# First group's score rows placed by 0/1 matmuls instead of a DRAM round trip, with the set-up work re-ordered around it

## The edit

The first group's rows no longer go through DRAM. Six float32r matmuls with 0/1 matrices (built by GpSimd from the identity) put the two parts of tile 0 on their partitions in PSUM; ScalarE and VectorE copy them into `kx` and `qx`. For this the clearing of `qx` is one GpSimd memset at the start of the kernel, that of `kx` rows falls away, and VectorE clears the 0/1 matrices first of all. Only tile 0 is rotated by VectorE, tiles 1 to 5 by GpSimd, which also adds the bias of V after a ScalarE copy. The first maxima stand directly behind the placed rows, and TensorE's other work (rest of tile 2, V, modulation rows, all of the second batch element) is cut into 14 pieces, one behind each maximum. VectorE normalises the second batch element after the first two maxima, and no longer clears the output bank.

```diff
...
-        PROJ_BANK = [4, 5, 3, 6, 4, 5]
-        ROT_BANK = [7, 2, 0, 7, 6, 4]
-        ROWS_BANK = [1, 7]
+        PROJ_BANK = [4, 5, 4, 6, 4, 5]
+        ROT_BANK = [7, 5, 7, 7, 6, 4]
+        ROWS_BANK = [5, 7]
+        PLACE_BANK = [1, 7, 0]
...
+        place = nc.alloc_sbuf_tensor_at("sb_place", [P, PAIRS + 1, PARTS, P], F32, offset=experts_at)
+        parts_0 = nc.alloc_sbuf_tensor_at("sb_parts_0", [P, PARTS, T], F32, offset=experts_at + 4 * CHUNK)
+        cos_part = wbuf[:, 2 * CHUNK:2 * CHUNK + T]
+        k_ones = wbuf[:, 3 * CHUNK:3 * CHUNK + 1]
+        v_words = [w[:, 0:TB * HKV * HD] for w in b0_words[0]]
+        tile_words, tile_parts = b0_words + b1_words, [parts_0[:]] + b0_parts[1:] + b1_parts
...
-            sp.wait_ge(consts, 2)
-            sp.wait_ge(rows_clear, 1)
             for a in range(PARTS):
                 sp.wait_ge(split_by_dve, a + 1)
-                if a == PARTS - 1:
-                    sp.dma_start(q_rows(0, 0, G), q_parts(0, 0, G)).then_inc(q0_written, 16)
                 sp.dma_start(k_rows(0)[:, a], copies(tile_parts[0][0:Q_ROW, a, :])).then_inc(kx_written, 16)
-            sp.wait_ge(q0_written, 16)
-            for h in range(HALVES):
-                sp.dma_start(qx[BASE[h]:BASE[h] + ROWS, 0, :, :],
-                             qx_dram[0:G].rearrange("(i h) r t -> h r i t", h=HALVES)[h]).then_inc(qk_in[0], 16)
-            sp.wait_ge(kx_written, 16 * PARTS)
-            for h in range(HALVES):
-                sp.dma_start(kx[BASE[h]:BASE[h] + ROWS, 0, :], kx_dram[0]).then_inc(qk_in[0], 16)
             sp.dma_start(q_rows(0, G, Q_ENDS[0]), q_parts(0, G, Q_ENDS[0])).then_inc(q1_written, 16)
-            sp.wait_ge(split_by_dve, 2 * PARTS)
-            sp.dma_start(q_rows(0, Q_ENDS[0], Q_ENDS[1]), q_parts(0, Q_ENDS[0], Q_ENDS[1])).then_inc(qx_written, 16)
...
-            pool.wait_ge(consts, 2)
-            for h in range(HALVES):
-                nc.gpsimd.memset(kx[BASE[h] + ZERO_ROW:BASE[h] + SHIFT_ROW].rearrange("p a b -> p (a b)"),
-                                 0.0).then_inc(rows_clear, 1)
-                pool.wait_ge(rows_clear, h + 1)
+            nc.gpsimd.memset(qx[:, 1:].rearrange("p a b c -> p (a b c)"), 0.0).then_inc(rows_clear, 1)
+            pool.wait_ge(ident_done, 1)
+            pool.wait_ge(place_clear, 1)
+            for a in range(PARTS):
+                for i in range(PAIRS + 1):
+                    lo = Q_ROW + i * HALVES * HD
+                    source = ident[:, lo:lo + HALVES * HD].rearrange("p (h d) -> p h d", h=HALVES) if i < PAIRS else \
+                        ident[:, 0:HD].unsqueeze(1).to_broadcast([P, HALVES, HD])
+                    to = place[:, i, a, :].rearrange("p (h z) -> p h z", h=HALVES)[:, :, 0:ROWS].rearrange(
+                        "p h (d x y) -> p h d x y", x=PARTS, y=PARTS)
+                    for z in range(PARTS):
+                        nc.gpsimd.tensor_copy((to[:, :, :, z, a] if i < PAIRS else to[:, :, :, a, z]).bitcast(F32R),
+                                              source).then_inc(place_done, 1)
             for b in range(B):
                 ts = slice(b * TB, (b + 1) * TB)
                 pool.wait_ge(var_done, b + 1)
                 nc.gpsimd.tensor_tensor(rstd[:, ts], rstd[:, ts], minus_half[:, ts],
                                         ALU.pow).then_inc(rstd_done, 1)
                 pool.wait_ge(rstd_done, b + 1)
-                nc.gpsimd.memset(qx[BASE[b] + ZERO_ROW:BASE[b] + SHIFT_ROW].rearrange("p a b c -> p (a b c)"),
-                                 0.0).then_inc(rows_clear, 1)
-                pool.wait_ge(rows_clear, HALVES + b + 1)
...
+            def save_v(b):
+
+                pool.wait_ge(v_copied, b + 1)
+                dst = v_cols[:, b * HKV:(b + 1) * HKV, :, 0:HD]
+                for k in range(TB):
+                    nc.gpsimd.tensor_tensor(
+                        dst[:, :, k, :],
+                        v_words[b][:, k * HKV * HD:(k + 1) * HKV * HD].rearrange("p (h d) -> p h d", h=HKV),
+                        bv_sb[:].rearrange("p (h d) -> p h d", h=HKV), ALU.add).then_inc(vx_done, 1)
+
+            pool.wait_ge(consts, 3)
+            pool.wait_ge(vo_bias_in, 32)
             pool.wait_ge(rope_in, 48)
-            for n in range(2, 6):
+            for n in range(1, 6):
+                if n in (2, 4):
+                    save_v(n // 2 - 1)
                 r = TILE_ROWS[n]
                 biased_w, turned_w = (w[0:r, :] for w in tile_words[n])
                 hi, lo = (tile_parts[n][0:r, a, :] for a in range(PARTS))
-                pool.wait_ge(rot_copied, n - 1)
+                pool.wait_ge(rot_copied, n)
...
+            def copy_v(b):
+
+                act.wait_ge(v_proj_done, b + 1)
+                act.wait_ge(split_by_dve, PARTS)
+                nc.scalar.copy(v_words[b], bank[V_BANK[b]][:, 0:TB * HKV * HD]).then_inc(v_copied, 1)
+
             modulate(0, 1)
-            for n in range(3):
-                add_bias(n)
+            add_bias(0)
+            add_bias(1)
+            act.wait_ge(placed, 1)
+            act.wait_ge(rows_clear, 1)
+            act.wait_ge(consts, 3)
+            nc.scalar.activation(kx[:, 0, :].bitcast(F32R), bank[PLACE_BANK[PAIRS]][:], ACT.Identity,
+                                 bias=k_ones).then_inc(first_k_in, 1)
+            act.wait_ge(placed, 3)
+            nc.scalar.copy(qx[:, 0, 1, :].bitcast(F32R), bank[PLACE_BANK[1]][:]).then_inc(first_k_in, 1)
+            copy_rotated(1)
+            add_bias(2)
+            copy_v(0)
+            copy_rotated(2)
             copy_rows(0)
             copy_rows(1)
-            copy_rotated(2)
+            act.wait_ge(first_turned, 1)
+            nc.scalar.copy(shift_rows[:, 0, :], last_bank[0:PARTS * G * TB, 0:P]).then_inc(first_shift, 1)
             modulate(1, 0)
             modulate(1, 1)
             add_bias(3)
             add_bias(4)
             copy_rotated(3)
             add_bias(5)
-            act.wait_ge(first_turned, 1)
-            nc.scalar.copy(shift_rows[:, 0, :], last_bank[0:PARTS * G * TB, 0:P]).then_inc(first_shift, 1)
             copy_rotated(4)
+            copy_v(1)
             copy_rotated(5)
...
+            nc.vector.memset(place[:].rearrange("p a b c -> p (a b c)"), 0.0).then_inc(place_clear, 1)
+            link(nc.vector.memset(k_ones, 0.0))
+            for h in range(HALVES):
+                link(nc.vector.memset(k_ones[BASE[h] + ZERO_ROW:BASE[h] + BROWS], 1.0))
...
+            def rope_split():
+
+                biased_w, turned_w = tile_words[0]
+                hi, lo = (parts_0[:, a, :] for a in range(PARTS))
+                dve.wait_ge(biased, 1)
+                link(nc.vector.tensor_tensor(cos_part, biased_w, cos_sb, ALU.mult))
+                dve.wait_ge(rotated, 1)
+                nc.vector.tensor_tensor(turned_w, bank[ROT_BANK[0]][:], sin_sb, ALU.mult).then_inc(rot_read, 1)
+                dve.wait_ge(rot_read, 1)
+                link(nc.vector.tensor_tensor(turned_w, turned_w, cos_part, ALU.add))
+                nc.vector.tensor_copy(hi.bitcast(F32R), turned_w).then_inc(split_by_dve, 1)
+                dve.wait_ge(split_by_dve, 1)
+                nc.vector.tensor_tensor(lo.bitcast(F32R), turned_w, hi, ALU.subtract).then_inc(split_by_dve, 1)
 
             dve.wait_ge(rope_in, 48)
-            rope_split(0)
-            rope_split(1)
-            normalise(1, xn, rstd_done, xn_done)
-            save_v(0)
+            rope_split()
+            dve.wait_ge(placed, 2)
+            dve.wait_ge(rows_clear, 1)
+            nc.vector.tensor_copy(qx[:, 0, 0, :].bitcast(F32R), bank[PLACE_BANK[0]][:]).then_inc(first_q_in, 1)
...
+                if n == 0:
+                    normalise(1, xn, rstd_done, xn_done)
                 if n == TB - 1:
                     split_max(0)
-                if n == TB:
-                    save_v(1)
-
-            dve.wait_ge(rot_copied, 3)
-            nc.vector.memset(o_bank[:], 0.0).then_inc(o_clear, 1)
...
             project(0)
+            project(1, [0])
             pe.wait_ge(mod_saved, 2)
             rotate(0)
-            project(1)
-            project_v(0)
-            rotate(1)
-            project(2)
-            pe.wait_ge(wmod_rest_in, 16)
-            mod_rows(0)
+            project(1, [1])
+            project(2, [0])
+
+            def place_rows(i, a):
+
+                return nc.tensor.matmul(bank[PLACE_BANK[i]][:], place[:, i, a, :].bitcast(F32R),
+                                        parts_0[:, a, :].bitcast(F32R), start=(a == 0), stop=(a == PARTS - 1))
+
+            pe.wait_ge(place_done, PARTS * PARTS * (PAIRS + 1))
+            pe.wait_ge(hT_by_act, 1)
             pe.wait_ge(rot_read, 1)
-            mod_rows(1)
-            rotate(2)
-            transpose_x(1)
+            for a in range(PARTS):
+                pe.wait_ge(split_by_dve, a + 1)
+                for i in (PAIRS, 0, 1):
+                    last = place_rows(i, a)
```

(129 more changed lines are left out.)

## What the kernel has to compute

```python
mod = (silu(c) @ wmod).reshape(2, 6, 1, 256)          # shift, scale, gate, twice
h = layernorm(x) * (1 + ca) + sa
Q, K, V = h @ Wq.T + bq, h @ Wk.T + bk, h @ Wv.T + bv # 32 / 8 / 8 heads of 8
Q, K = rope(Q, K)                                     # x*cos + rot_half(x)*sin
w = softmax(Q @ K.T / sqrt(8))                        # each K, V head serves 4 Q heads
x = x + ga * ((w @ V) @ Wo.T + bo)
h = layernorm(x) * (1 + cb) + sb
x = x + gb * top1_moe(h, w_gate, w1, w2)              # 8 experts, capacity 128, gelu
```

## Baseline

| | |
|---|---|
| measured time, median of 3 runs | 332.65 us (329.88 to 332.71) |
| the profiled execution's own time; its span | 328.26 us; 326.5 us |
| granted TensorE clock, mean | 0.974 |
| TensorE busy | 303.2 us (93%) |
| VectorE / ScalarE / GpSimd busy | 229.2 (70%) / 165.5 (51%) / 98.1 (30%) us |
| TensorE busy, 20 to 30 us / 30 to 35 / 35 to 40 / 40 to 45 / 45 to 50 | 10.00 / 4.50 / 5.00 / 3.66 / 5.00 us |
| first transpose of x, first projection, first maximum's matmul, first exponential's matmul | 12.36, 16.83, 32.38, 51.67 us |

### Profiler output for the unedited kernel

How to read it: one execution, slowest core, us unless ns; L and a number is a source line. 1 busy time by engine, 2 the same in 40 slices (tenths; PEclk the granted TensorE clock), 3 DMA queues, 4 the chain that set the end, 5 groups by cost and what they waited for, 6 DMA issues and landing times.

```text
span 326.5 us, 4736 instructions
## 1 busy us (share of the span) xinstructions
PE 303.2 (93%) x1743; PEld 160.0 (49%) x1743; DVE 229.2 (70%) x369; ACT 165.5 (51%) x320; POOL 98.1 (30%) x100
## 2 busy tenths in 40 slices
PE   7689887999999999999999999999987799999991
PEld 4342343333334334334343343345455599999990
DVE  6845889899999989999999899724657513223321
ACT  1013314678777887887878878874510022111110
POOL 6470769438995000000000000000005743222231
PEclk9799997899999999999999999999997999999997
DMA  7707625676445743354335422401204159000100
GB/s 225 270 11 231 189 68 149 242 259 183 141 129 185 217 145 81 135 179 139 93 129 179 142 82 89 132 2 47 84 0 162 58 143 318 30 31 32 32 29 27
DMA packets 25408, 40.95 MB, mean 125 GB/s; under 512 B 3429, under 2 KB 17029, under 8 KB 25258
## 3 DMA queue, kind: packets, MB, share of 16 engines
q1 hardware_dynamic: 23098, 33.70, 32.8%
q0 software_dynamic: 2288, 6.96, 6.6%
HBM read 30.28 MB, written 10.53 MB: 125 GB/s over the span
## 4 chain that ended last, share of the span: by engine, by line
PE 82%; DVE 12%; issue 2%; ACT 2%; POOL 1%; POOLq 0%; DVEq 0%; ACTq 0%
PE bank L1114 20%; PE bank L1140 18%; PE max_pair L1103 10%; PE max_pair L1365 9%; PE bank L1380 8%; DVE sb_negmax L774 5%; PE bank L1026 2%; PE max_pair L1161 1%; PE bank L1326 1%; DVE sb_probs L720 1%; PE bank L1034 1%; PE max_pair L1188 1%; PE max_pair L1147 1%; PE max_pair L997 1%; PE bank L1042 1%
## 5 line engine op out<-in xcount | busy, mean ns | idle before, releaser
L774 DVE TENSOR_REDUCE sb_negmax<-max_pair 128x2 f32<-128x1024 f32 x128 | 150.5, 1219 | 14.7 <-PE max_pair L1103 14.6
L648 ACT ACTIVATE sb_probs<-bank 128x512 f32<-128x512 f32 x256 | 134.0, 604 | 37.0 <-PE bank L1114 36.6
L1114 PE MATMUL bank<-sb_qx,sb_kx 64*128 64x512 f32 x256 | 88.6, 473 | 0.9 <-ACT sb_probs L648 0.9
L1114 PEld LDWEIGHTS bank<-sb_qx,sb_kx 64*128 64x128 f32 x256 | 36.0, 187 | 69.6 <-ACT sb_probs L648 62.4
L1140 PE MATMUL bank<-sb_probs,sb_vx 128*18 128x512 f32 x512 | 68.3, 605 | 0.5
L1103 PE MATMUL max_pair<-sb_kx,sb_qx 62*128 62x512 f32 x256 | 57.1, 437 | 2.7 <-DVE sb_negmax L774 2.6
L525 POOL TENSOR_TENSOR sb_rstd<-sb_rstd,sb_minus_half 128x4 f32<-128x4 f32 x2 | 2.1, 1028 | 142.1 <-DVE sb_rstd L715 142.1
L1103 PEld LDWEIGHTS max_pair<-sb_kx,sb_qx 62*128 62x128 f32 x256 | 25.1, 188 | 16.8 <-DVE sb_negmax L774 9.9
L676 ACT ACTIVATE sb_late<-max_pair 128x512 f32<-128x512 f32 x16 | 9.6, 597 | 41.1 <-PE max_pair L1365 41.1
L1365 PE MATMUL max_pair<-sb_attn,sb_experts 128*128 128x128 f32 x256 | 29.8, 275 | 0.6 <-DVE sb_attn L951 0.6
L1365 PEld LDWEIGHTS max_pair<-sb_attn,sb_experts 128*128 128x128 f32 x256 | 29.5, 192 | 1.0 <-issue 0.7
(11 more groups left out here) (169 smaller groups left out, 276.3 us busy)
## 6 DMA issues: line engine op xcount, KB each, us to landing
sb_experts<-w_in SPq DMA_DIRECT2D x16, 1024.0 KB, 5.5
sb_qx<-qx_scratch SPq DMA_DIRECT2D x32, 128.0 KB, 2.3
sb_kx<-kx_scratch SPq DMA_DIRECT2D x32, 64.0 KB, 2.1
qx_scratch<-sb_experts POOLq DMA_DIRECT2D x3, 512.0 KB, 5.1
routed_scratch<-sb_experts POOLq DMA_DIRECT2D x1, 1040.0 KB, 6.8
sb_probs<-routed_scratch SPq DMA_DIRECT2D x8, 130.0 KB, 2.5
sb_x<-x_in SPq DMA_DIRECT2D x2, 512.0 KB, 4.7
sb_experts<-wmod_in SPq DMA_DIRECT2D x1, 1024.0 KB, 8.1
```

What stands on the lines that cost most here:

```text
L648: nc.scalar.activation(probs[:, j % 2, i, :], exp_bank[n % 3][:], ACT.Exp, scale=SCALE).then_inc(tile_taken, 1)
L774: nc.vector.tensor_reduce(negmax[:, g % 2, :, i, j], max_pair[n % 2][:], AX_X, ALU.max, negate=True).then_inc(slot_taken, 1)
L1114: nc.tensor.matmul(exp_bank[n % 3][:], kx[rows_h, g % SLOTS, j * P:(j + 1) * P].bitcast(F32R), qx[rows_h, g % SLOTS, i // HALVES, :].bitca ...
```

## Expected

TensorE itself, not the DRAM round trip, was taken as the limit ahead of the first exponential. Gains of 3.7 us (front) and 2.5 us (loop start) less 2.1 us lost gave about -4 us: 328.3 us, range 324.5 to 331.8 us.

## Measured

The kernel now needs 0.57% more time.

The changed kernel takes 331.19 us (median of 20 runs, 328.49 to 332.47), the kernel before, run beside it, 329.57 us (20 runs, 327.53 to 332.71). The ratio is 1.0057, with a 95% interval of 1.0037 to 1.0078: slower, by a little. The profiled execution took 330.06 us, with a span of 328.3 us.

The account below looks back on a forecast made before the run.

Parts of the forecast that it names:

- the front: Start to first projection: qx cleared before the first normalisation brings transposes some 2 us, first projection about 3.7 us earlier, clock kept.
- Bringing the first maximum forward by itself buys little: Ahead of the first exponential: TensorE is the limit, about 28 us of work, some 3 us of gaps; only the order changes.
- the placing matmuls: Ahead of the first exponential: six added TensorE matmuls that place rows, costing about 1.4 us.
- the work moved into a gap: Ahead of the first exponential: 0.9 us of TensorE work moved into a gap, subtracted from the placing matmuls' 1.4 us.
- More waits in the stretch, about 1.6 us: Ahead of the exponentials: normalisation beside GpSimd's rope tile, ScalarE's modulation behind the shift copy, last rotated copy; about 1.6 us lost.
- that rival: Before the exponentials: GpSimd's placing copies delay the reciprocal root, rope work stalls normalisation; near 334 us; slower by over 1%: 0.08.
- The loop starts without the clock's fall, 2.5 us: Loop start, 50 to 60 us: spreading pieces to the last maximum avoids TensorE's 1.65 us idle and 0.50 clock; gains 2.5 us.

## Looking back

### Why the prediction was wrong

The forecast was a sum: 3.7 us gained by earlier projections (the front), 2.5 us gained at the start of the attention loop, and 2.1 us lost ahead of the first exponential, together about 4 us faster. Measured, the kernel became 0.6% slower. The forecast gave 0.60 to faster by over 1%, 0.32 to within 1%, which is what came, and 0.08 to slower by over 1%. The 331.19 us lie inside the forecast range of 324.5 to 331.8 us, but that is luck: the forecast started from 332.65 us, the median of three runs, and in twenty runs the kernel before takes 329.57. From there the forecast saving of about 4 us would have ended near 325.5 us; the measured change went the other way, by 1.6 us.

**The main cause.** The change made the front 3.37 us earlier, and lost 4.7 us again by putting VectorE's normalisation of the second batch element beside GpSimd's first rope tile. The normalisation took 3.88 us instead of 1.4, TensorE stood idle for 2.32 us, and then ran at half clock for about 5 us. From the first maximum's matmul to the first exponential's it took 32.16 us; with the two parted it took 27.44 us, in the same way when the normalisation was moved to an earlier place and when GpSimd's first rope tile was held back until the normalisation was done. With that normalisation moved to a stretch in which GpSimd has no rope work, and nothing else changed, the kernel takes 326.05 us, 0.9878 of before (0.9817 to 0.9939); with the clash it takes 331.19 us, 1.0057 (1.0037 to 1.0078). With the clash left in and two filler matmuls put into TensorE's gap, so that the clock held, it takes 327.46 us, 0.9934 (0.9900 to 0.9968). With GpSimd's tile held back, only one of four executions gained (324.92 us; the median is 330.11), and what the others lost in the loop is told below as open.

**The front, right.** The forecast was that the first normalisation, freed of the GpSimd memset beside it, would start the projections 3.7 us earlier. They started 3.37 us earlier: the transposes began 1.99 us earlier, and they and the clock filler behind them took 0.7 us less each. Of the filler's 2.55 us the half clock had taken 0.67, and not about half as the forecast read it. The clock was not kept throughout as forecast (0.63 during the transposes). And this gain reaches the end where nothing eats it: the kernel before, with nothing but those memsets moved behind the normalisation, takes 325.37 us, 0.9866 of before, and its first exponential comes at 47.33 us instead of 51.67.

**"Bringing the first maximum forward by itself buys little", right.** It came 10.5 us earlier, and the exponentials no earlier: TensorE has all the projections to do before them in either order. From the first projection to the first exponential the old order takes 34.84 us; the new one takes 35.83 us without the clash (15.96 to 51.79). So placing by matmuls and the new order cost about 1 us here, near the 0.5 us that the sum had for the placing matmuls (1.4 us) less the work moved into a gap (0.9).

**"More waits in the stretch, about 1.6 us", the step that failed.** The sum put the normalisation beside GpSimd's rope tile, ScalarE's queue and the last rotated copy together at 1.6 us, and the clock at nothing. Taken apart, the stretch from the first projection to the first exponential reads:

| stretch from first projection to first exponential | us | difference |
|---|---|---|
| old order (16.83 to 51.67) | 34.84 | |
| new order, normalisation moved away from GpSimd's tile (15.96 to 51.79) | 35.83 | +1.0: placing and order |
| new order, GpSimd's tile held back instead (13.60 to 49.44) | 35.84 | the same |
| new order, clash, clock held by filler matmuls (13.74 to 51.97) | 38.23 | +2.4: TensorE's wait |
| as changed (13.46 to 54.01) | 40.55 | +2.3: half clock behind the wait |

In all, the stretch grew by 5.7 us where the sum had 2.1. The wait alone is larger than the whole term, and the half clock doubles it. Both could be expected from the trace of the kernel before: there a normalisation beside GpSimd took 4.64 us instead of 1.37 and left TensorE's transposes at half clock, which was used to price the front, but not the same operation at its new place, where GpSimd's rope tile runs for 6 us (22.72 to 28.70). The forecast did name a normalisation stalled by GpSimd's longer rope work as the way to a slower kernel, with a time of 334 us, and gave a slowdown of over 1% a chance of only 0.08. The other half of that rival, GpSimd's placing copies delaying the reciprocal root, did not come: the copies were done at 6.02 us, and the root waited for VectorE until 8.38.

The Trainium skill, page "SBUF — State Buffer", section "Who interferes with whom", says that VectorE's tensor_scalar can run in a mode that takes the port pair shared with GpSimd, that whoever issues first holds it for the whole instruction while the other blocks, and that tensor_reduce never contends. The trace agrees: one part of the normalisation took 1.43 us where four take 1.38 us alone, and a maximum (a tensor_reduce) took 1.23 us both beside the rope tile (at 23.83 us) and with GpSimd idle (at 43.68 us).

**"The loop starts without the clock's fall, 2.5 us", wrong in this kernel.** The forecast was that the loop, which before began with idle TensorE and a clock of 0.50, would begin without both. In the changed kernel the granted clock is 0.57 from 55 to 60 us and 0.74 from 60 to 65. From the first exponential to the second group of value matmuls it was 9.83 us before and 8.66 changed, a gain of 1.2 us. The gain forecast is there when the clock holds: 6.65 us (51.79 to 58.44) in the execution with the normalisation moved and 7.65 us (51.97 to 59.62) in the one with filler matmuls in TensorE's gap, in both of which the clock was 1.00 from 50 to 65 us.

**What stays open.** In the profiled pair the loop takes back all but 0.2 us of the 2.3 us by which the exponentials came late (219.97 against 219.77 us): 1.2 us at its start and 1.0 us between 80 and 95 us, where the chain of the kernel before runs through VectorE's maxima for 42% of the time from 76 to 95 us. The part behind it is 1.6 us longer, eight value matmuls at about 237 us taking 1.91 us instead of 1.05 at a clock of 0.50. All four profiled kernels in the new order show that fall, the two in the old order do not, and two of the four are faster than before all the same. So it does not decide. Why it falls there is open: in the 25 us up to 235 us TensorE does the same 141 matmuls in both kernels, at a clock of 1.00, only 0.2 us later. Nor was it shown what sets the lengths of the waits for shift rows in the loop when the front is earlier (1.03 us in the execution with the normalisation moved, 3.19 us in one with GpSimd's tile held back, none in the changed kernel).

### What to carry to other kernels

Before an operation is moved, look at what the engine that shares a port with it does at the new place, and price it there: here the same normalisation cost 1.4 us or 3.9 us by its neighbour alone. Here TensorE's wait of 2.3 us had to be counted twice, since the half clock behind it cost as much again; two filler matmuls in the gap were worth 1.2%. And try the cheap part of a large change alone: moving the two memsets behind the normalisation, one line, gave 1.3%, as much as the best form of the whole change that was run (1.2%).

### What was not expected of the hardware

Filling one gap of 2.3 us not only kept 1.00 behind it but went with a clock of 1.00 from 55 to 60 us, 25 us later, where the unfilled kernel had 0.57. That the one follows from the other is not shown: with GpSimd's tile held back there was no gap either, and the clock was 0.77 from 50 to 55 us and 0.89 from 55 to 60. The Trainium skill, page "TensorE: Matmul & The Clock Gate", section "What's actually happening", says that the half clock is the default and that activity lifts it; the fall to 0.50 behind the gap, and 1.00 with filler in it, agree.

In one execution a small transfer became the longest wait of the loop's first groups: two transfers of 8 KB of shift rows took 7 us from issue to the matmul that waited for it (68.96 to 76.00 us) in a stretch with the DMA engines 98% busy. It was the run in which GpSimd's first tile started 4 us later; that its later writes are the reason is inferred, not shown.
